# A recommender tower: one-hot products in turns, last products packed before a store, weights loaded later

## The diff under test

The one-hot products of a bank's two fields alternate, product by product, as one accumulation: the first product of the first field alone opens it and the last of the second field alone closes it. A piece of the first field is now followed by the same half of the second, and the two are freed together. In step 0 a one-hot bank and a transposed bank alternate, as in later steps. VectorE's low parts of the tables and its pieces in step 0 wait for each other in the new order. The weights are loaded at the end of turn 0, after the dense inputs of step 1, and the result of the seventh step is stored after the last packing. The diff, cut to its core:

```diff
@@ -65,12 +65,9 @@
     VEC_BANKS = 3
 
 
-    FIRST_ORDER = (("onehot", 0), ("onehot", 1), ("rows0", 0), ("onehot", 2), ("rows0", 1), ("onehot", 3),
-                   ("rows0", 2), ("rows0", 3), ("onehot", 4), ("rows0", 4))
-    LATER_ORDER = tuple((kind, c) for c in range(5) for kind in ("onehot", "rows0"))
+    FIRST_ORDER = tuple((kind, c) for c in range(5) for kind in ("onehot", "rows0"))
     SECOND_ORDER = tuple(("rows1", c) for c in range(ROWS_CHUNKS))
-    assert sorted(FIRST_ORDER) == sorted(LATER_ORDER)
-    STEP_CHUNKS = len(LATER_ORDER) + len(SECOND_ORDER)
+    STEP_CHUNKS = len(FIRST_ORDER) + len(SECOND_ORDER)
 
 
     REST = (("rows1", 0), ("pairs0", 0), ("pairs0", 1), ("pairs0", 2), ("pairs0", 3), ("pairs0", 4), ("pairs0", 5),
@@ -93,7 +90,7 @@
         return tuple((kind, n) for kind, n in (LAST_REST if k == STEPS - 1 else REST) if k or kind not in LAYERS)
 
     def chunk_order(k):
-        return (FIRST_ORDER if k == 0 else LATER_ORDER) + SECOND_ORDER
+        return FIRST_ORDER + SECOND_ORDER
 
     def chunk_on_dve(kind, c):
         return kind == "rows1" and c % 2 == 1
@@ -118,6 +115,16 @@
     PIECES = 2 * NO
     RING = 4
     AHEAD = 4
+
+    def piece_at(q):
+
+        if q // 4 == NO // 2:
+            return NO - 1, q % 4
+        return 2 * (q // 4) + q % 2, q % 4 // 2
+
+    def pieces_of_field(i):
+
+        return 1 + max(q for q in range(PIECES) if piece_at(q)[0] == i)
 
     IDS_GROUP = 3
     IDS_GROUPS = NO // IDS_GROUP
@@ -302,7 +309,8 @@
         def _(sp):
             def load_ids(k, g):
 
-                wait(sp, s_onehot, (k - 1) * PIECES + 2 * IDS_GROUP * (g + 1))
+                if k:
+                    sp.wait_ge(s_onehot, (k - 1) * PIECES + max(pieces_of_field(i) for i in range(g * IDS_GROUP, (g + 1) * IDS_GROUP)))
                 fields = slice(g * IDS_GROUP, (g + 1) * IDS_GROUP)
                 sp.dma_start(ids_bc[:, fields], ids_onehot[fields, k * STEP:(k + 1) * STEP].partition_broadcast(P)).then_inc(s_ids[g], 16)
 
@@ -315,6 +323,15 @@
                 rows_of = tables[ONEHOT[i]].rearrange("(p r) d -> p r d", r=ROWS_PER_PART)
                 for p0, p1 in TABLE_SPLITS:
                     sp.dma_start(tab_raw[p0:p1, i], rows_of[p0:p1]).then_inc(s_tab_in[i], 16)
+
+            def load_weights():
+                for i in range(W1_PIECES):
+                    sp.dma_start(w1_raw[:, i * W1_CHUNKS:(i + 1) * W1_CHUNKS],
+                                 w1[:, i * W1_CHUNKS:(i + 1) * W1_CHUNKS, :]).then_inc(s_w_in[i], 16)
+                sp.dma_start(w2_raw[:], w2).then_inc(s_w_in[W1_PIECES], 16)
+                sp.dma_start(w3_sb[:], w3).then_inc(s_small_in, 16)
+                sp.dma_start(b1_sb[:], b1).then_inc(s_small_in, 16)
+                sp.dma_start(b2_sb[:], b2).then_inc(s_small_in, 16)
 
             def store_y(k):
                 sp.wait_ge(s_y, k + 1)
@@ -366,14 +383,6 @@
             load_ids(1, 0)
             load_ids(1, 1)
             load_ids(1, 2)
-            for i in range(W1_PIECES):
-                sp.dma_start(w1_raw[:, i * W1_CHUNKS:(i + 1) * W1_CHUNKS],
-                             w1[:, i * W1_CHUNKS:(i + 1) * W1_CHUNKS, :]).then_inc(s_w_in[i], 16)
-            sp.dma_start(w2_raw[:], w2).then_inc(s_w_in[W1_PIECES], 16)
-            sp.dma_start(w3_sb[:], w3).then_inc(s_small_in, 16)
-            sp.dma_start(b1_sb[:], b1).then_inc(s_small_in, 16)
-            sp.dma_start(b2_sb[:], b2).then_inc(s_small_in, 16)
-
             for k in range(STEPS):
 
                 more = k + 1 < STEPS
@@ -389,9 +398,12 @@
                 if more:
                     load_dense(k + 1, 0)
                     load_dense(k + 1, 1)
-                if k:
+                if not k:
+                    load_weights()
+                elif more:
                     store_y(k - 1)
             last_pack(STEPS - 1)
+            store_y(STEPS - 2)
             store_y(STEPS - 1)
             sp.wait_ge(s_out, 16 * STEPS)
 
@@ -441,21 +453,23 @@
             def onehot_chunk(k, c):
                 j = chunk_number(k, "onehot", c)
                 wait_bank(j)
-                for i in range(2 * c, min(NO, 2 * c + 2)):
-                    if k == 0:
-                        pe.wait_ge(s_split_hi, i + 1)
-                        pe.wait_ge(s_split_lo, i + 1)
-                    for half in range(2):
-                        piece = k * PIECES + 2 * i + half
-                        pe.wait_ge(s_onehot, piece + 1)
-                        for r in range(HALF):
-                            row = half * HALF + r
-                            for tab in (tab_hi, tab_lo):
-                                mm = nc.tensor.matmul(ps_vec[j % VEC_BANKS][:, (i % 2) * STEP:(i % 2 + 1) * STEP],
-                                                      tab[0:TABLE_PARTS, i, row, :], onehot[0:TABLE_PARTS, piece % RING, r, :],
-                                                      start=(row == 0 and tab is tab_hi),
-                                                      stop=(row == ROWS_PER_PART - 1 and tab is tab_lo))
-                        mm.then_inc(s_onehot_used, 1)
+
+                fields = range(2 * c, min(NO, 2 * c + 2))
+                if k == 0:
+                    pe.wait_ge(s_split_hi, fields[-1] + 1)
+                    pe.wait_ge(s_split_lo, fields[-1] + 1)
+                for half in range(2):
+                    piece = k * PIECES + 4 * c + len(fields) * half
+                    pe.wait_ge(s_onehot, piece + len(fields))
+                    for r in range(HALF):
+                        row = half * HALF + r
+                        for tab in (tab_hi, tab_lo):
+                            for n, i in enumerate(fields):
+                                mm = nc.tensor.matmul(ps_vec[j % VEC_BANKS][:, n * STEP:(n + 1) * STEP],
+                                                      tab[0:TABLE_PARTS, i, row, :], onehot[0:TABLE_PARTS, (piece + n) % RING, r, :],
+                                                      start=(row == 0 and tab is tab_hi and n == 0),
+                                                      stop=(row == ROWS_PER_PART - 1 and tab is tab_lo and n == len(fields) - 1))
+                    mm.then_inc(s_onehot_used, len(fields))
 
             def rows_chunk(k, t, c):
                 j = chunk_number(k, f"rows{t}", c)
@@ -476,7 +490,7 @@
                 p = k * SETS_OF_STEP + t * SETS + u
                 if u == 0:
 
-                    last = k * STEP_CHUNKS + (STEP_CHUNKS if t else len(LATER_ORDER)) - 1
+                    last = k * STEP_CHUNKS + (STEP_CHUNKS if t else len(FIRST_ORDER)) - 1
                     pe.wait_ge(s_vec_act, copied_by(False, last))
                     wait(pe, s_vec_dve, copied_by(True, last))
                 if p >= PAIR_BANKS:
@@ -542,7 +556,7 @@
                 mm.then_inc(s_m3, 1)
 
             for k in range(STEPS):
-                for kind, c in FIRST_ORDER if k == 0 else LATER_ORDER:
+                for kind, c in FIRST_ORDER:
                     if kind == "onehot":
                         onehot_chunk(k, c)
                     else:
@@ -680,16 +694,20 @@
             def split_low(n):
                 dve.wait_ge(s_split_hi, n + 1)
                 wait(dve, s_split_lo, n)
+                if n < NO:
+                    dve.wait_ge(s_onehot, 2 * n + 2 if 2 * n < AHEAD else 2 * n)
                 _, _, raw, hi, lo = splits[n]
                 nc.vector.tensor_tensor(lo, raw, hi.bitcast(F32), ALU.subtract).then_inc(s_split_lo, 1)
 
             def onehot_piece(k, q):
                 piece = k * PIECES + q
-                i, half = q // 2, q % 2
+                i, half = piece_at(q)
                 dve.wait_ge(s_row_off, k * IDS_GROUPS + i // IDS_GROUP + 1)
                 wait(dve, s_onehot_used, piece + 1 - RING)
 
                 wait(dve, s_onehot, piece)
+                if k == 0:
+                    wait(dve, s_split_lo, q // 2 if q < AHEAD else q // 2 + 1)
                 for r in range(HALF):
                     mk = nc.vector.tensor_scalar(onehot[0:TABLE_PARTS, piece % RING, r, :], row_off[0:TABLE_PARTS, i, :],
                                                  float(half * HALF + r), None, ALU.is_equal)
```

## The computation

```python
# 2048 samples, 26 embedding tables, 128 numbers per row
e = jnp.stack([tbl_f[ids[:, f]] for f in range(26)], axis=1)
T = jnp.concatenate([r_dense[:, None, :], e], axis=1)        # 27 vectors per sample
Z = jnp.einsum('bnd,bmd->bnm', T, T)
z = Z[:, iu0, iu1]                                           # the 351 pairs n < m
h = jnp.concatenate([z, r_dense], axis=1)
h = jnp.maximum(h @ W_top1 + b_top1, 0.0)                    # 479 -> 512
h = jnp.maximum(h @ W_top2 + b_top2, 0.0)                    # 512 -> 256
y = h @ W_top3                                               # 256 -> 1
```

## The kernel as it stood

| what | value |
|---|---|
| time, median of 3 runs | 411.43 us |
| the profiled execution: its own time, its span | 411.99 us, 410.1 us |
| TensorE busy | 362.4 us (88%) |
| TensorE busy in 113 to 155 us (about one step) | 41.38 of 42.00 us |
| VectorE, ScalarE, GpSimd busy | 58%, 53%, 67% |
| DMA share and granted TensorE clock, 28 to 44 us | 0.95, 0.96 |
| the same, 44 to 62 us | 0.92, 0.85 |
| the same, 62 to 71 us | 0.22, 0.74 |
| the same, 71 to 89 us | 0.74, 1.00 |
| 64 pair products from 63.06 us; from 367.73 us | 8.00 us; 6.24 us |
| ScalarE's high part of the last `packed`, VectorE's low part | 0.85 us, 0.97 us |
| one product of the last dense layers: 396 to 401 us; from 404 us | 0.21 us; 0.12 us |

### One profiled run, no edit

The page is one execution under the profiler, slowest core; times in us unless marked ns, Lnnn a source line. Parts: engine busy times, 40 slices in busy tenths (PEclk is TensorE's granted clock), DMA queues, the critical chain, the costliest instruction groups (busy, mean ns, idle before and its releaser), DMA issues.

```text
span 410.1 us, 8139 instructions
## 1 busy us (share of the span) xinstructions
PE 362.4 (88%) x3072; PEld 348.5 (85%) x3072; DVE 239.1 (58%) x719; ACT 218.7 (53%) x312; POOL 274.7 (67%) x285
## 2 busy tenths in 40 slices
PE   0676859999999999999999999999999999989447
PEld 0575848989899999989999989999999999989346
DVE  0588426876668474856577456847484758653111
ACT  1348624556554656466546655465556564654213
POOL 6767677777777777777777776777777777721020
PEclk9969977999999999999999999999999999999959
DMA  4999892773249922873269524872289325301110
GB/s 113 245 235 175 105 252 61 126 166 82 61 95 155 137 56 60 140 151 93 59 125 153 108 58 101 143 134 55 67 161 123 90 59 119 91 22 35 34 38 2
DMA packets 47839, 43.93 MB, mean 107 GB/s; under 512 B 29305, under 2 KB 40603, under 8 KB 47801
## 3 DMA queue, kind: packets, MB, share of 16 engines
q1 hardware_dynamic: 38809, 25.04, 35.3%
q0 software_dynamic: 8992, 18.37, 17.5%
HBM read 37.84 MB, written 5.55 MB: 106 GB/s over the span
## 4 chain that ended last, share of the span: by engine, by line
PE 78%; DMA 8%; ACT 5%; SPq 4%; issue 3%; POOL 1%; DVE 1%; DVEq 0%; ACTq 0%
PE ps_vec L454 29%; PE ps_pair L487 23%; PE ps_mlp L493 6%; PE ps_vec L472 6%; PE ps_mlp L495 6%; PE ps_mlp L494 6%; DMA tab_lo_raw<-tbl 4%; ACT vecs L589 3%; SPq L317 3%; DMA rows<-tbl,idx 3%; PE ps_mlp L540 2%; POOL rows L416 1%; DVE onehot L694 1%; DMA products<-prods 1%; DMA packed<-products 1%
## 5 line engine op out<-in xcount | busy, mean ns | idle before, releaser
L416 POOL DMA_INDIRECT rows<-tbl,idx x272 | 270.2, 993 | 89.8 <-issue 74.1
L454 PE MATMUL ps_vec<-onehot,tab_hi 125*128 125x256 f32 x576 | 149.0, 296 | 21.5 <-DVE tab_lo L684 14.1
L694 DVE TENSOR_SCALAR onehot<-ids_bc 125x256 fp32r<-125x256 f32 x576 | 148.1, 319 | 25.7 <-ACT ids_bc L579 9.1
L589 ACT ACTIVATE vecs<-ps_vec 128x512 f32<-128x512 f32 (+1 forms) x104 | 106.3, 1133 | 75.8 <-PE ps_vec L454 68.1
L454 PE MATMUL ps_vec<-onehot,tab_lo 125*128 125x256 f32 x576 | 144.3, 288 | 0.0
L454 PEld LDWEIGHTS ps_vec<-onehot,tab_hi 125*128 125x128 f32 x576 | 113.4, 197 | 23.7 <-issue 21.5
L454 PEld LDWEIGHTS ps_vec<-onehot,tab_lo 125*128 125x128 f32 x576 | 113.6, 197 | 0.0
L487 PEld LDWEIGHTS ps_pair<-vecs 128*107 128x107 f32 x1024 | 100.2, 176 | 12.1 <-ACT vecs L589 12.1
L487 PE MATMUL ps_pair<-vecs 128*107 128x104 f32 x1024 | 103.5, 261 | 7.0 <-ACT vecs L589 7.0
L710 DVE COPY prods<-ps_pair 107x416 f32<-107x416 f32 x64 | 37.9, 592 | 86.4 <-PE ps_pair L487 86.3
L597 ACT ACTIVATE prods<-ps_pair 107x416 f32<-107x416 f32 x64 | 33.3, 520 | 41.1 <-PE ps_pair L487 36.0
(11 more groups left out here) (36 smaller groups left out, 229.9 us busy)
## 6 DMA issues: line engine op xcount, KB each, us to landing
ids_bc<-ids_onehot SPq DMA_DIRECT2D x24, 384.0 KB, 9.4
products<-prods SPq DMA_DIRECT2D x30, 169.0 KB
rows<-tbl,idx POOLq DMA_INDIRECT x272
tab_lo_raw<-tbl SPq DMA_DIRECT2D x9, 448.0 KB
dense_in<-dense SPq DMA_DIRECT2D x16, 64.0 KB, 6.8
w_lo_raw<-w SPq DMA_DIRECT2D x4, 256.0 KB, 12.4
packed<-products SPq DMA_DIRECT2D x8, 78.0 KB
w_lo_raw<-w SPq DMA_DIRECT2D x1, 512.0 KB, 12.0
```

Of the source, the lines that this page charges most:

```text
L416: nc.gpsimd.indirect_dma_start(out=rows[:, i % ROW_SLOTS, :], out_offset=None, in_=tables[f], in_offset=bass.IndirectOffsetOnAxis(ap=idx[: ...
L454: mm = nc.tensor.matmul(ps_vec[j % VEC_BANKS][:, (i % 2) * STEP:(i % 2 + 1) * STEP], tab[0:TABLE_PARTS, i, row, :], onehot[0:TABLE_PARTS, ...
L589: nc.scalar.activation(dst, src, ACT.Copy).then_inc(s_vec_act, 1)
L694: mk = nc.vector.tensor_scalar(onehot[0:TABLE_PARTS, piece % RING, r, :], row_off[0:TABLE_PARTS, i, :], float(half * HALF + r), None, ALU. ...
```

## Measured

Run time stayed within half a per cent, down by 0.45%.

The changed kernel takes 409.77 us (median of 6 runs, 408.9 to 410.93) against 411.52 us for the kernel before in the same comparison: a ratio of 0.9955, with a 95% interval of 0.9938 to 0.9973. It is faster, but by 1.75 us, not by the 18 us forecast. The profiled execution took 409.07 us, with a span of 407.2 us.

The account below looks back on a forecast made before the run. It took TensorE, over 98% busy in steady steps, as the bound, with gains at the two ends: 411.4 - 9 - 2.5 - 5.5 - 1.5 = 393 us, range 385 to 400.

Parts of the forecast that it names:

- the end: Last tile: with the seventh store behind the packing, TensorE continues near 386.6 us, not 395.6 us: 9 us less.
- the start: Step 0: weights moved behind the first transposes remove TensorE's waits for gathered rows and restore full clock: 5.5 us net.
- the two ends: Kernel's beginning and finish, where TensorE waits; claimed to be what counts, as TensorE is busy over 98% in steady steps.
- Taking turns: One-hot products: alternating fields avoids a possible cost of adding to the same region, up to 9 us; 1.5 us counted.
- The strongest way to lose: Steady steps: buffers freed in pairs make TensorE wait 0.3 us at each of 64 pairs, 19 us: 412 us; slower 0.03.
- 2.5 us of clock: After the last tile's wait: idle below 2 us lets 27 products run at 0.12 us instead of 0.21 us.
- 1.5 us was counted for the new order: Step 0: a deduction of 1.5 us because each bank now needs both its tables first.
- 5.1 us of waits was counted: Step 0: TensorE's waits of 2.85 and 2.24 us for gathered rows should both go once the weights move.
- the 1.7 us that was counted: Step 0: pair products after the waits should run at full clock, 8.0 us becoming 6.3 us.

## Looking back

### Why the gain was 1.75 us and not 18 us

**The main cause.** The change lets the one-hot products of a bank's two fields take turns, and for this TensorE waits for the one-hot pieces, and frees them, two at a time. This handling in pairs added about 1.5 us to each of seven steps, and these 10.8 us ate most of what the end (8.0 us) and the start (5.7 us) gained. With the turns alone undone the kernel took 398.81 us, 12.2 us less than the kernel before (ratio 0.9704, 0.9657 to 0.9751). With the products field by field, but pieces waited for and freed two at a time, it took 410.04 us again.

**How it works.** VectorE makes the pieces in a ring of four and needs 1.25 us for each; TensorE uses one in 0.96 us, or 1.07 us with its share of the transposes. Before, TensorE freed the first piece of a step 0.96 us into the step's one-hot work and VectorE worked on from there. The head start of four pieces was used up just when this work ended: in one step VectorE finished its last piece at 179.71 us and TensorE began on it at 179.76 us. In turns the first two pieces come free together, 1.92 us into the work, so VectorE starts its 14 further pieces about 1 us later, and TensorE can go on only when two more are there. VectorE becomes the chain: its one-hot comparisons on the chain that ended last hold 18% of the span, 1% before. When VectorE made only three of the four comparisons of each piece, with the turns kept, TensorE waited only once for a piece and a late step took 44.0 us, against 44.2 us before and 45.7 us in the changed kernel. How the 1.5 us divide between the later freeing and the wait for two pieces was not measured.

**The prediction, step by step.**

- *TensorE is busy over 98% of the time in the steady steps, so only the two ends count.* This is the step that failed. A busy share of 98% says who is the limit, not how close the next engine is: VectorE's last piece was ready 0.05 us before TensorE took it, and a start 1 us later was enough to turn the order. The share hardly showed the loss either: over five steps it was 98.6% before and 97.6% after, though each step took 1.5 us longer. The profile records a one-hot product as busy for 0.28 us while the next starts 0.12 us after it (161.58 and 161.70 us in the kernel before), so a short wait between two products does not appear as idle time.
- *Taking turns gains 1.5 us, up to 9 us if adding to the same region costs time.* Wrong in sign: it costs 10.8 us. The 0.01 us from which it was worked out (0.12 against 0.11 us) lay between one-hot products of 256 columns and transposes of 128 columns, so it could not show what adding costs. The products themselves run at the same pace: 32 of them with alternating halves took 3.90 us (158.80 to 162.70 us) against 3.85 us before.
- *The strongest way to lose: pairs make TensorE wait 0.3 us at each of 64 pairs, 19 us, and the time is 412 us.* The mechanism was the right one, given too little weight. The size was 1.5 us a step, on average 0.19 us at each of the eight pairs of a step. That 412 us is near the measured 409.77 us is luck: the loss was 8 us smaller than this, and the end and the turns gave 5 us less than the sum had counted for them.
- *The end gains 9 us, as the packed features come before the seventh result is out, and 2.5 us of clock.* The mechanism was right: with the store moved alone the tail fell from 42.4 to 34.5 us and the kernel took 404.82 us against 411.06 us. The size was 8.0 us, not 11.5 us: TensorE went on 6.9 us sooner, and what follows took 1.0 us less. The transfer of the products took 6.49 us on the chain instead of 3.45 us: both engines now write at the same time, while before SyncE's half went alone. So the features came 2.1 us after the seventh result was out, TensorE stood idle for 3.42 us, and its granted clock fell to 1.2 GHz once more: the products after the gap ran at 0.21 us each up to 397.5 us. The Trainium skill says ("DMA: Bandwidth & Descriptors", section "Issuing engines are not separate DMA queues") that transfers started from several engines run on the same 16 DMA engines and interleave; this trace agrees, with the 6.49 us. The 16 engines were busy for 0.53 of these 6.5 us, and for 0.44 of the time of SyncE's half alone, so what held the transfers to that pace is not shown.
- *The start gains 5.5 us, because the weights no longer hold up the gathered rows.* The size came out (5.7 us), in part by luck. The first tile's pair products start 2.4 us later (50.14 instead of 47.79 us), where 1.5 us was counted for the new order; from there to the second tile's it takes 9.0 us instead of 15.3 us, where 5.1 us of waits was counted; and the clock gives the 1.7 us that was counted. The weights are not the whole reason: with them moved alone the kernel gained 2.2 us (408.59 against 410.81 us). TensorE then still stood idle for 2.6 us ahead of the last rows, and its granted clock was 0.51 in the products that followed. Against that run, the changed kernel issues the last gather of step 0 at 49.55 us instead of 50.90 us, while TensorE gets to the first tile's pair products at 50.14 us instead of 47.44 us; it finds the last rows there, and its clock stays at 1.00. That the new order does this is only read from the traces; it was not tried by itself.

### What to carry to other kernels

When a change makes two engines hand over buffers in larger lots, count the ring in lots: a ring of four pieces freed in pairs is a ring of two, and its producer starts later by the time of one more piece. Before trusting that the busiest engine sets the pace alone, put the producer's time for one buffer (1.25 us here) beside the consumer's (1.07 us with its other work) and see how much of the head start is left at the end of a stage. A gain at either end of a kernel adds up with the rest only if nothing in the repeated middle got longer, so measure one steady step on its own, by its length and not by a busy share.

### What the runs showed of the hardware

- Alternating the target between the two halves of a bank does not speed up products that add to PSUM: 0.12 us for each product of 256 columns in both orders. The Trainium skill gives N / 2.4 + 2.5 ns for one product of N columns taken by itself on a warm engine ("TensorE: Matmul & The Clock Gate", section "Back-to-back issue gap"), which as an estimate is 109 ns here. In these streams of weight loads and products both kernels measure about 120 ns at a granted clock of 1.00, and the measurement decides.
- With TensorE's wait before the last layers cut from 10.35 to 3.42 us, the granted clock still fell to its lower level, and products that take 0.12 us at the higher one took 0.21 us until 397.5 us.
- A short wait of TensorE can hide in its busy share: with the pieces handled in pairs, five steps took 7.7 us longer, and 5.2 us of it was recorded as busy time (223.10 against 217.93 us for the same products).
- GpSimd's gathers come next: with three of VectorE's four comparisons in each piece, TensorE waited 5.5 us for gathered rows, of which GpSimd issues one lot every 1.25 us.
